# A macaron block on one core: down projection as one float32 matmul, and routed silu products taken by VectorE from PSUM

### Which function is being tuned?

```python
x = x + 0.5 * ffn(layernorm(x))
x = x + attention(layernorm(x))       # linear attention: cumulative sum of k*v, 16 heads of 8
x = x + 0.5 * ffn(layernorm(x))       # the same weights again

def ffn(x):
    shared = (silu(x @ shared_w_gate.T) * (x @ shared_w_up.T) @ shared_w_down.T)   # 352 hidden
    shared = shared * sigmoid(x @ shared_gate_w.T)
    rw, sel = top_k(softmax(x @ gate_w.T), 2)      # 16 experts, 2 chosen per token
    combine[token, sel] = rw / rw.sum()
    for each expert e:                              # 64 hidden each, computed densely
        h = silu(x @ w_gate[e]) * (x @ w_up[e])
        out += combine[:, e] * (h @ w_down[e])
    return out + shared
```

### What was edited?

The down projection becomes one matmul of type float32 on the unsplit `h` and the unsplit weights, in place of three fp32r ones; the compiler issues a float32 matmul of this size as two instructions. The rounding of `h` (ScalarE), its low part (VectorE) and the split of the down weights go away. For the routed blocks VectorE makes `sc` as spread times `sg`, reading the spread straight from `pc`, right before `h` of the same block; ScalarE's copy and GpSimd's multiply of these blocks go away. The shared blocks keep both. `pc` is now handed back by VectorE's multiply, so the spread matmul of a block waits for `sc` of the block before it. The spread matmul stands between `gate` and `up` in TensorE's order, as before.

```diff
 SPREAD = NE * FF // P + 1
 RW = NE + 2
+ROUTED = SPREAD - 1
 HEADS, HD = 16, 8
 EPS = 1e-5
...
         rw_s = sb("rw_s", [P, RW])
         wq_s, wk_s, wv_s, wc_s = (sb(n, [P, P]) for n in ("wq_s", "wk_s", "wv_s", "wc_s"))
         lt_s = sb("lt_s", [P, HD])
...
         cT = {s: sb(f"cT_{s}", [P, TOK], F32R) for s in ffns + ("second",)}
         cs_shared = sb("cs_shared", [P, TOK])
-        sg, cs, sc, h32 = (sb(n, [P, BUFS, TOK]) for n in ("sg", "cs", "sc", "h32"))
-        hh, hl = (sb(n, [P, BUFS, TOK], F32R) for n in ("hh", "hl"))
+        sg, sc, h32 = (sb(n, [P, BUFS, TOK]) for n in ("sg", "sc", "h32"))
         kT, qT = sb("kT", [P, TOK]), sb("qT", [P, TOK])
 
         vhl = sb("vhl", [P, 2, TOK], F32R)
...
 
             return x_next if s == "f1" else xs[residual(s, u)]
 
-        def spread_in(b):
-
-            return cs[:, b % BUFS] if b < SPREAD - 1 else cs_shared[:]
+        def scaled(s, u, b):
+
+            f = ffns_before(s, u)
+            if b < ROUTED:
+                return s_routed, f * ROUTED + b + 1
+            return s_shared, f * (BLOCKS - ROUTED) + b - ROUTED + 1
+
+        def scaled_before(s, u, b, back):
+
+            f = ffns_before(s, u)
+            if b >= back:
+                return scaled(s, u, b - back)
+            if isinstance(f, int) and f == 0:
+                return None
+            return s_shared, (f - 1) * (BLOCKS - ROUTED) + b - back + BLOCKS - ROUTED + 1
 
...
                     return
                 s, u, b, n, w, _ = now
-                pool.wait_ge(s_cs, spread_of(s, u, b) + 1)
+                if b < ROUTED:
+                    return
+                pool.wait_ge(s_cs, ffns_before(s, u) + 1)
                 pool.wait_ge(s_sg, n + 1)
                 if not isinstance(n, int) or n >= REUSE:
                     pool.wait_ge(s_h, n - REUSE + 1)
-                nc.gpsimd.tensor_tensor(sc[0:w, b % BUFS], sg[0:w, b % BUFS], spread_in(b)[0:w],
-                                        ALU.mult).then_inc(s_sc, 1)
+                nc.gpsimd.tensor_tensor(sc[0:w, b % BUFS], sg[0:w, b % BUFS], cs_shared[0:w],
+                                        ALU.mult).then_inc(s_shared, 1)
 
...
                 if now := block_of(i, steady, slot):
                     s, u, b, n, w, _ = now
                     act.wait_ge(s_g, n + 1)
-                    if not isinstance(n, int) or n >= REUSE:
-                        act.wait_ge(s_sc, n - REUSE + 1)
+                    if used := scaled_before(s, u, b, REUSE):
+                        act.wait_ge(*used)
                     nc.scalar.activation(sg[0:w, b % BUFS], pg[0:w, :], ACT.Silu).then_inc(s_sg, 1)
-                    if b < SPREAD:
+                    if b == ROUTED:
                         act.wait_ge(s_c, spread_of(s, u, b) + 1)
-                        nc.scalar.activation(spread_in(b), pc[:], ACT.Copy).then_inc(s_cs, 1)
-
-            def rest(i, steady, slot):
-
-                if before := block_of(i, steady, slot - 1):
-                    _, _, b, n, w, _ = before
-                    act.wait_ge(s_h, n + 1)
-                    if not isinstance(n, int) or n >= REUSE:
-                        act.wait_ge(s_d, n - REUSE + 1)
-                    nc.scalar.activation(hh[0:w, b % BUFS], h32[0:w, b % BUFS], ACT.Copy).then_inc(s_hh, 1)
+                        if used := scaled_before(s, u, b, ROUTED + 1):
+                            act.wait_ge(*used)
+                        nc.scalar.activation(cs_shared[:], pc[:], ACT.Copy).then_inc(s_cs, 1)
 
             def high_half(w, dst, src, loads=1):
                 act.wait_ge(s_win[w], 16 * loads)
                 nc.scalar.activation(dst, src, ACT.Copy).then_inc(s_whi[w], 1)
-
-            def down_high(u, i, steady):
-                high_half("wd", wd_h[:, 0:FULL, :], wd_s[:, 0:FULL, :], 2)
-                high_half("wd", wd_h[0:WIDTH[-1], FULL, :], wd_s[0:WIDTH[-1], FULL, :], 2)
 
             def at_weights(u, i, steady):
...
                                                  0.0, ALU.mult, ALU.add).then_inc(s_cum, 1)
                 return f
 
-            def start(i, steady, slot):
-
-                if before := block_of(i, steady, slot - 2):
-                    _, _, b, n, w, _ = before
-                    dve.wait_ge(s_hh, n + 1)
-                    nc.vector.tensor_tensor(hl[0:w, b % BUFS], h32[0:w, b % BUFS],
-                                            hh[0:w, b % BUFS].bitcast(F32), ALU.subtract).then_inc(s_hlo, 1)
-
             def main(i, steady, slot):
 
                 if before := block_of(i, steady, slot - 1):
-                    _, _, b, n, w, par = before
+                    s, u, b, n, w, par = before
+                    if b < ROUTED:
+                        dve.wait_ge(s_sg, n + 1)
+                        dve.wait_ge(s_c, spread_of(s, u, b) + 1)
+                        nc.vector.tensor_tensor(sc[0:w, b % BUFS], pc[0:w, :], sg[0:w, b % BUFS],
+                                                ALU.mult).then_inc(s_routed, 1)
                     dve.wait_ge(s_u, n + 1)
-                    dve.wait_ge(s_sc, n + 1)
+                    dve.wait_ge(*scaled(s, u, b))
+                    if not isinstance(n, int) or n >= BUFS:
+                        dve.wait_ge(s_d, n - BUFS + 1)
                     nc.vector.tensor_tensor(h32[0:w, b % BUFS], pu[par][0:w, :], sc[0:w, b % BUFS],
                                             ALU.mult).then_inc(s_h, 1)
 
                 dve.wait_ge(s_whi[w], n)
                 nc.vector.tensor_tensor(dst, src, hi.bitcast(F32), ALU.subtract).then_inc(s_wlo[w], 1)
 
-            def down_low(u, i, steady):
-                low_half("wd", wd_l[:, 0:FULL, :], wd_s[:, 0:FULL, :], wd_h[:, 0:FULL, :])
-                low_half("wd", wd_l[0:WIDTH[-1], FULL, :], wd_s[0:WIDTH[-1], FULL, :], wd_h[0:WIDTH[-1], FULL, :], 2)
-
...
             def down(s, u, b, n, w, par):
 
-                pe.wait_ge(s_hlo, n + 1)
+                pe.wait_ge(s_h, n + 1)
                 if b == 0 and not (isinstance(n, int) and n == 0):
 
                     if s == "f1" and isinstance(u, int) and u == 1:
                     else:
                         pe.wait_ge(s_y["f1"], u + 2)
                 if isinstance(n, int) and n == 0:
-                    pe.wait_ge(s_wlo["wd"], 2)
-                h, l = hh[0:w, b % BUFS], hl[0:w, b % BUFS]
-                nc.tensor.matmul(py[:], wd_h[0:w, b, :], h, start=b == 0, stop=False)
-                nc.tensor.matmul(py[:], wd_h[0:w, b, :], l, start=False, stop=False)
-                nc.tensor.matmul(py[:], wd_l[0:w, b, :], h, start=False, stop=b == BLOCKS - 1).then_inc(s_d, 1)
+                    pe.wait_ge(s_win["wd"], 32)
+                nc.tensor.matmul(py[:], wd_s[0:w, b, :], h32[0:w, b % BUFS], start=b == 0,
+                                 stop=b == BLOCKS - 1).then_inc(s_d, 1)
 
             def gate(s, u, b, n, w, par):
                 if b == 0:
                     return
                 if b == 0:
                     pe.wait_ge(s_cT[s], u + 1)
-                if isinstance(n, int) and n == 0:
+                if b > 0:
+                    pe.wait_ge(*scaled(s, u, b - 1))
+                elif isinstance(n, int) and n == 0:
                     pe.wait_ge(s_sel, 1)
                 else:
```

More of the change, by code:

```diff
@@ L219, in macaron @@
         wd_s = sb("wd_s", [P, BLOCKS, P])
-        wd_h, wd_l = sb("wd_h", [P, BLOCKS, P], F32R), sb("wd_l", [P, BLOCKS, P], F32R)
         rw_s = sb("rw_s", [P, RW])
@@ L281, in macaron @@
         s_gpc, s_sel, s_rep = sem("pool_consts"), sem("sel_ready"), sem("rep_ready")
-        split = ("rw", "wg", "wu", "wd", "wq", "wk", "wv")
-        s_win = {w: sem(f"{w}_in") for w in split[:4]}
+        split = ("rw", "wg", "wu", "wq", "wk", "wv")
+        s_win = {w: sem(f"{w}_in") for w in ("rw", "wg", "wu", "wd")}
         s_whi = {w: sem(f"{w}_hi") for w in split}
@@ L287, in macaron @@
             "low_done", "bm_ready", "bmix_done", "mixin_done", "mx_ready", "mix_done"))
-        s_g, s_sg, s_u, s_c, s_cs, s_sc, s_h, s_hh, s_hlo, s_d = (sem(n) for n in (
-            "gate_ready", "silu_done", "up_ready", "spread_ready", "spread_done", "scaled_done",
-            "h_done", "h_hi", "h_lo", "down_done"))
+        s_g, s_sg, s_u, s_c, s_cs, s_routed, s_shared, s_h, s_d = (sem(n) for n in (
+            "gate_ready", "silu_done", "up_ready", "spread_ready", "spread_done", "routed_scaled", "shared_scaled",
+            "h_done", "down_done"))
         s_st6 = {s: sem(f"{s}_stats6") for s in stages}
@@ L330, in iterations, with schedule @@
             run(UNITS + 1, False)
-        def schedule(i, steady, side, start=None, main=None, rest=None, end=None):
+        def schedule(i, steady, side, main=None, end=None):
             front, middle, behind = places(i, steady)
-            once = {0: ["down", "keep"], 1: ["downlow"], 2: ["halves"], 3: ["squares", "values"], 4: ["operand"],
```

(17 more changed lines are left out.)

### Where does the old version spend its time?

How to read it: one execution, slowest core, us unless ns; L and a number is a source line. 1 busy time by engine, 2 the same in 40 slices (tenths; PEclk the granted TensorE clock), 3 DMA queues, 4 the chain that set the end, 5 groups by cost and what they waited for, 6 DMA issues and landing times. The chain is left out here.

```text
span 701.0 us, 9032 instructions
## 1 busy us (share of the span) xinstructions
PE 589.9 (84%) x2394; PEld 417.0 (59%) x2394; DVE 598.7 (85%) x1224; ACT 347.2 (50%) x633; POOL 373.7 (53%) x299
## 2 busy tenths in 40 slices
PE   2888778987899888988899888988899888976796
PEld 1675336754666556755676556755576656632574
DVE  4677878999899998899889998899889987887874
ACT  3755214743565445754556435753556444620473
POOL 4545243556644765556644666556735655524452
PEclk9999898999999999999999999999999999988997
DMA  6000000000000000000000000000000000000000
GB/s 208 15 1 0 16 1 1 0 17 0 16 0 1 15 16 0 2 15 0 15 0 0 15 15 0 0 15 0 15 0 0 1 15 2 0 1 0 0 16 15
DMA packets 11325, 7.91 MB, mean 11 GB/s; under 512 B 704, under 2 KB 10912, under 8 KB 11296
## 3 DMA queue, kind: packets, MB, share of 16 engines
q1 hardware_dynamic: 10864, 6.80, 3.1%
q10 hardware_dynamic: 432, 0.78, 0.3%
HBM read 5.48 MB, written 2.10 MB: 11 GB/s over the span
## 5 line engine op out<-in xcount | busy, mean ns | idle before, releaser
L478 POOL TENSOR_TENSOR sc<-sg,cs 128x512 f32<-128x512 f32 x128 | 171.0, 1337 | 143.6 <-ACT cs L571 133.1
L787 DVE TENSOR_TENSOR hl<-h,hh 128x512 fp32r<-128x512 f32 (+1 forms) x176 | 156.1, 887 | 30.5 <-ACT hh L580 29.9
L580 ACT ACTIVATE hh<-h 128x512 fp32r<-128x512 f32 (+1 forms) x176 | 111.0, 631 | 128.6 <-DVE h L796 127.6
L568 ACT ACTIVATE sg<-pg 128x512 f32<-128x512 f32 (+1 forms) x176 | 105.0, 597 | 95.6 <-PE pg L866 94.5
L461 POOL TENSOR_TENSOR prod<-cum,qT 128x512 f32<-128x512 f32 x64 | 96.3, 1505 | 100.6 <-DVE cum L778 84.3
L796 DVE TENSOR_TENSOR h<-pu,sc 128x512 f32<-128x512 f32 (+1 forms) x176 | 119.6, 680 | 6.9 <-POOL sc L478 6.7
L778 DVE TENSOR_TENSOR_SCAN cum<-ones,kv 128x512 f32<-128x512 f32 x64 | 119.5, 1867 | 4.7
L988 PE MATMUL py<-hh,wd_h 128*128 128x512 f32 (+1 forms) x176 | 86.8, 493 | 29.6 <-DVE hl L787 29.6
L478 POOL TENSOR_TENSOR sc<-sg,cs_shared 128x512 f32<-128x512 f32 (+1 forms) x48 | 64.2, 1337 | 58.9 <-ACT sg L568 35.0
L968 PE MATMUL pa<-prod,mix 128*128 128x512 f32 x128 | 68.8, 627 | 16.4 <-POOL prod L461 16.3
L571 ACT ACTIVATE cs<-pc 128x512 f32<-128x512 f32 x128 | 75.9, 593 | 0.6 <-PE pc L1013 0.6
(11 more groups left out here) (146 smaller groups left out, 931.0 us busy)
## 6 DMA issues: line engine op xcount, KB each, us to landing
x_next<-in_x SPq DMA_DIRECT2D x8, 256.0 KB, 2.7
out<-x_out SPq DMA_DIRECT2D x8, 256.0 KB, 2.3
cst<-in_const SPq DMA_DIRECT2D x1, 904.0 KB, 8.2
wg_s<-in_wg SPq DMA_DIRECT2D x1, 688.0 KB, 5.0
wu_s<-in_wu ACTq DMA_DIRECT2D x1, 688.0 KB, 8.5
wd_s<-in_wd SPq DMA_DIRECT2D x1, 640.0 KB, 9.7
cst<-in_const ACTq DMA_DIRECT2D x1, 64.0 KB, 2.9
wq_s<-in_wq SPq DMA_DIRECT2D x1, 64.0 KB, 5.1
```

The lines of the kernel that those rows point to most:

```text
L478: nc.gpsimd.tensor_tensor(sc[0:w, b % BUFS], sg[0:w, b % BUFS], spread_in(b)[0:w], ALU.mult).then_inc(s_sc, 1)
L568: nc.scalar.activation(sg[0:w, b % BUFS], pg[0:w, :], ACT.Silu).then_inc(s_sg, 1)
L580: nc.scalar.activation(hh[0:w, b % BUFS], h32[0:w, b % BUFS], ACT.Copy).then_inc(s_hh, 1)
L787: nc.vector.tensor_tensor(hl[0:w, b % BUFS], h32[0:w, b % BUFS], hh[0:w, b % BUFS].bitcast(F32), ALU.subtract).then_inc(s_hlo, 1)
```

### How long did it take before?

| what | value |
|---|---|
| median time of 3 runs | 707.3 us |
| span of the profiled execution | 701.0 us |
| PE busy | 589.9 us (84%), 2,394 instructions |
| PE weight loads busy (overlap PE) | 417.0 us (59%) |
| DVE busy | 598.7 us (85%), 1,224 instructions |
| ACT busy | 347.2 us (50%) |
| POOL busy | 373.7 us (53%) |
| POOL `sc` of the routed blocks (L478) | 128 times, 171.0 us, 1,337 ns each |
| ACT copies of the spread, `cs` (L571) | 128 times, 75.9 us |
| ACT rounding, `hh` (L580) | 176 times, 111.0 us |
| granted TensorE clock, 300 to 580 us | 1.00 |

### Did it help?

New time over old: 1.0258, so slower.

The changed kernel took 724.2 us (median of four runs, 723.45 to 725.09) against 706.05 us before (702.97 to 708.35). The ratio is 1.0258, with a 95% interval of 1.0226 to 1.0290: 18 us slower. The kernel before has one run more here than in the table ahead, hence the small shift of its median. The profiled execution of the changed kernel has a span of 723.0 us. Its mean granted TensorE clock was 0.976, that of the kernel before 0.973, so the clock does not explain the loss.

A forecast was written before the change was run, and what follows sets the result against it. TensorE was to become the bound: a load of about 575 us (545 before, float32 matmuls adding 27) plus 80 us of stalls gave 655 us, expected between 622 and 694.

The forecast's parts named there:

- the coupling: Routed blocks: spread matmul waits mid-slot for VectorE's product of the block before, with one bank; allowed for within 80 us of stalls.
- estimated load of 575 us on TensorE: TensorE's true load with tails taken off: about 575 us after the change, from 545 before.
- 80 us of stalls: TensorE's waits in mid-slot for VectorE's product of the block before: 80 us kept over its 575 us load.
- VectorE's relief: VectorE loses 156.1 us of low parts, gains 87 us of products; with quicker scans, busy time 599 to about 510 us.
- A gain from a quieter GpSimd: VectorE's scans, 1.87 us each, get shorter as GpSimd loses 171 us of work: another 20 us estimated.
- TensorE's price: Down projection: float32 pair 0.86 us against 0.71 for three fp32r matmuls; 0.15 us more per block, 27 us over 176.
- The case named for the other side: Each of 128 routed blocks makes TensorE wait 0.8 us more: 102 us, half in existing waits, about 712 us; slower 0.07.

### Why was the prediction wrong?

The main cause of the measured 18 us: for the routed blocks TensorE can write the next spread into the single bank `pc` only after VectorE's product of the block before, and that product stands in VectorE's order behind attention and routing work which itself waits for TensorE. With ScalarE's copy put back, so that ScalarE frees the bank, and every product left on VectorE, the kernel took 652.3 us instead of 724.2, at nearly the same mean granted clock (0.972 and 0.976). The handing back by VectorE costs 72 us, and with the bank freed by ScalarE the change gains 54.

**The loads were sized well, but the total fits a kernel without the coupling.** The forecast of 655 us was an estimated load of 575 us on TensorE and 80 us of stalls, which it put down to the coupling: TensorE waiting in mid-slot for VectorE's product. The whole change with the bank freed by ScalarE has no such wait and took 652.3 us. That this is so near 655 us is partly luck, since the 80 us were meant for the coupling and match what is left without it.

**VectorE's relief was right.** Its busy time was forecast to fall from 599 to about 510 us by giving up 156 us of low parts and taking on 87 us of products; it fell to 498.4. The product took 0.681 us, forecast 0.68. A gain from a quieter GpSimd was estimated at 20 us for the scans: the scan fell from 1.87 to 1.48 us, 119.5 to 94.8 us in all, 25 us. (GpSimd's 171 us of products were called over half of its work; they are 46% of its 373.7 us of busy time. Nothing hangs on it.)

**TensorE's price was right.** A float32 matmul of 512 columns, issued as two instructions, was put at 0.86 us against 0.71 for three fp32r ones. Two such pairs one behind the other in the changed kernel show it in the timeline of TensorE (start us, duration us):

```profile
317.09 1.02 PE L963 MATMUL pa<-prod,mix 128*128 128x512 f32 x2
317.95 1.02 PE L982 MATMUL py<-h,wd_s 128*128 128x512 f32 x2
```

317.95 less 317.09 is 0.86 us. The Trainium skill, page "FP8 and Floating Point Precision", section "TensorE Precision Notes", says that a true FP32 matmul makes four passes through the array. The trace does not show passes, only two instructions; its time fits, with 0.86 us against 0.23 for one fp32r matmul, 3.7 times as long. The kernel with three fp32r matmuls in place of the pair, the low part of `h` left out, took 719.4 us against 724.2, so this price was nearly hidden behind the waiting.

**The step that failed is "I keep 80 us of such stalls over TensorE's 575 us".** The coupling was seen, but its wait was not worked out. The ground given for the size was that the kernel before stood 100 us above VectorE's load, and in that kernel the spread matmul never waited (0.0 us of idle time). With the bank freed by ScalarE the span is 651.7 us, 77 over the estimated 575: the 80 us cover only the stalls that are there without the coupling (51.4 us of them are waits of TensorE in the trace), and for the coupling itself the sum held next to nothing. It cost 72 us. The changed kernel's span of 723.0 us is 148 over the estimate. Counted from one start to the next, its spread matmuls began 67.9 us later in all than 0.23 us behind the matmul ahead of them; with the bank freed by ScalarE that sum is 1.3 us. VectorE's waits for TensorE are the other half of the same mutual waiting: 27.3 us before the attention products and 37.7 before the residual sum, against 1.4 and 11.3 us with the bank freed by ScalarE.

**The case named for the other side was the true one.** It had spread matmuls waiting for VectorE's side work, at 0.8 us for each of 128 blocks or 102 us, half of which would fall into waits that exist already, and ended at 712 us with a small chance. (Its sum does not come out: half of 102 us on the forecast of 655 gives 706.) Its mechanism is what happened. The 72 us are 0.56 us for each of the 128 blocks, less than 0.8, but they were not halved: TensorE's waits other than for the bank add up to 47.4 us in the changed kernel and to 51.4 with the bank freed by ScalarE, so about 4 us of the new wait fell into old ones. The product from PSUM without the float32 down projection took 818.8 us, 114 us over the kernel before, and the spread matmul waited 123.9 us in 115 times; part of that time may be its lower mean granted clock, 0.933 against 0.973.

What the order of one slot would have told: from the moment the spread of a block is written, TensorE has `up`, its side work, the down projection and the next `gate`, of which `up` to the value spread must come before VectorE can do its attention work at all. In one turn read from the changed kernel, TensorE wrote a spread at 308.06, VectorE stood 1.50 us for the value spread that TensorE issued at 309.79, then needed 0.69 us for `kv`, 1.22 for the scan and 0.67 for the product, and the next spread matmul started at 312.90 after TensorE had stood 1.17 us. That is 4.84 us for a slot, where 724.2 us over 176 blocks is 4.1 and 652.3 over 176 is 3.7. With the same instructions, but `up` issued ahead of the spread matmul, the kernel took 682.8 us: 41 of the 72 us come back when this one piece is taken out of the chain. The wait for the bank that remains there, 29.2 us, is about the rest. That VectorE's side work stands ahead of the product is read from the timeline; the product moved ahead of that work, or a second bank for the spread, was not tried.

The gain of the float32 down projection was thus real (45 us when made alone) and the direct read of PSUM, as it was ordered here, spent all of it and 18 us more.

### What carries over to other kernels?

Removing a copy out of PSUM also changes who frees the bank and when. Before doing it with a single bank, write down the ring of one slot, that is, the closed chain in which each engine waits for the other: which side work stands, in the consumer's program order, between its last read and this one, and whether any of it waits for the engine that wants the bank. An idle engine that copies the bank out early (here 76 us of ScalarE's time) can be worth more than the instruction it costs; where the copy must go, let the producer do all its independent work ahead of the matmul that needs the bank.

### What did the runs show of the hardware?

- A product of 128x512 took 1.34 us on GpSimd and 0.715 us on VectorE from SBUF. The kernel with the product on VectorE from ScalarE's copy ran at 0.9234 of the time before, against 0.9343 with the product on GpSimd, both with the float32 down projection. VectorE waited 61.6 us for GpSimd's products in the latter.
- VectorE's scan of 128x512 is longer beside GpSimd's work. In the changed kernel the 23 scans with GpSimd idle (under 0.1 us of its work beside them) took 1.22 us each, and the other 41 took 1.62 us on average; in the kernel before it was 11 scans at 1.22 us and 53 at 2.00. Together they give the means of 1.48 and 1.87 us.
- A matmul of 512 columns that starts after a wait is shown longer: the spread matmul lasts 0.50 us in the rows after a wait for the bank and 0.40 on average in the kernels without one. Its mean of 465 ns in the changed kernel is a sign of waiting, not of more work.
- TensorE's busy time rose from 589.9 to 615.4 us in the changed kernel and was 596.4 us in the fastest one, which has the same 2,218 matmul instructions. So it does not measure the load here.
